# A fused vision-tower block: transposes, sums of squares and the last tile's maximum reordered in the second half

## The chip, the cores and the metric

One core of a Trainium2 chip runs one program. The metric is the device time of one execution in microseconds (us). Three runs of the kernel before took 74.63, 74.69 and 75.2 us, median 74.69. TensorE is called PE, VectorE DVE, ScalarE ACT, GpSimd POOL, SyncE SP (it issues nearly all transfers).

## The reference, cut to what matters

```
h  = concat(cls_tok, patches(x) @ W)             # 16 images x 37 tokens = 592 tokens, D = 256
n  = layernorm(h)
q, k, v, u = split(n @ qkvu_w.T + qkvu_b)        # 8 heads of 32
q, k = rotate(silu(q)), rotate(silu(k))          # [x*cos, x*sin], 37 positions
o  = (q k^T * exp(slope * tril)) v               # inside each image
o  = o * rsqrt(mean(o^2) + 1e-6)
h  = h + (u * o) @ out_w.T + out_b
n2 = layernorm(h)
h  = h + quant_linear(relu(quant_linear(n2, w1, b1)), w2, b2)   # F = 1024
quant_linear(x, w, b): one scale for all of x from max(x); one scale per row of w from max|w|
```

The one maximum over the whole of n2 is what matters here: no quantised product of the feed-forward part can start before the last token's second layernorm is known.

## The kernel before, in words

Every engine has one queue written out by hand, and semaphores (`wait_ge`) order them. Nothing is scheduled by a planner: the order of the work is the order of the calls at the end of each engine's block (ACT L607 to L643, DVE L845 to L902, POOL L430 to L456, PE L1131 to L1210, SP L333 to L361).

The 592 tokens lie in 5 tiles of 128 (the last has 80), and for the attention in 6 groups of 3, 3, 2, 3, 3, 2 images (111, 111, 74, ... tokens); groups 0 to 2 are the first half (296 tokens), 3 to 5 the second. PE first embeds the patches (`embed`, L984). `ln1_stats` (DVE), `inv_sqrt` (POOL, L385) and `ln1_apply` (ACT, L540) normalise a tile, and `transpose_ln1` (PE, L993) turns it; `xT_high` (ACT) and `xT_low` (DVE) split it in two parts. `channel_proj` (PE, six products of 296 columns) makes q, k and u of a half, `value_proj` (six of 256) v of a group, both through `split_product` (L975 to L982, all rows L981). ACT reads q and k with `silu` and u with `gate`. DVE multiplies q and k by sines and cosines (`rotate`, L766) and SP moves the result to another layout (`rotT<-rot`, L351).

Then, for each group p: `scores(p)` (PE, L1036), `mask_scores(p)` (DVE, L786, semaphore em_done), `mix(p)` (PE, L1052, pv_done), `gated(p)` (DVE, L795, y_done), `squares(p)` (ACT, L573, sq_done). For each tile i: `sum_squares(i)` (PE, L1062) sums the squares, its result is scaled by `rms_stat` (DVE, L797, tiles 0 and 1) or `rms_square` (ACT, L596, tiles 2 to 4), POOL takes the inverse root (`rms_scale`), `out_proj(i)` (PE, L1066, two products k = 0 and 1) multiplies by out_w, `residual(i)` (DVE, L803, rows L809) adds. Tile 0 needs groups 0 and 1, tile 1 group 2, and so on to tile 4 with group 5.

After it the second layernorm of each tile: `ln2_sums`, `ln2_moments`, `ln2_eps` (DVE, L813 to L827; `ln2_stats` is the three together), `ln2_scale` and `ln2_moves` (POOL: inverse root, then the shift), `ln2_apply` (ACT; tile 3 on DVE), `transpose_ln2` (PE, L1076), `xh_out` (ACT, L590). `ln2_max` (DVE, L837) takes each token's maximum of h. As the normalisation is increasing, the maximum of n2 is that of (max(h) - mean) * rstd over the tokens. For tiles 0 to 2 POOL computes it (`mx1`, L450 to L454). For tiles 3 and 4 DVE computes `centre` = max - mean, ACT and DVE multiply the identity by it (`diag1`, L640 and L899), and PE multiplies each such diagonal by a broadcast rstd, which spreads the product over all partitions (`spread_max(0)`, L1108); `act_scale(0)` (DVE, L904) reduces all of it and inverts. Then the normalised activations are quantised (L915, L918) and FFN1 (L1225) starts.

The weights of the feed-forward part go a way of their own: `weight_max` (DVE, L738) and `weight_scales` (L741), `scale_weights` (POOL, L414), `weights_round` (ACT, L575), an SP transposing transfer (L355), `sum_weights` (PE, L1098).

PSUM has 8 banks; `acc_order` (L255 to L265) says in which order accumulators are filled and `banks` which bank each has. `acc_slot_free` (L959) waits until the bank's last content is read. Scores use banks 4 to 7, mix banks 2 and 3. `keep_warm` issues products without use.

Of the kernel before, what the change touches and what calls it, by code (L numbers as in the profile page):

```python
# [79 lines left out]
CONSTS = 15  # L80
# [8 lines left out]
ACC_BANKS, ACC_BANKS_LATE = (0, 1, 4, 5, 6, 7), (0, 1)  # L89
# [5 lines left out]
MAX_COLS = (2 * P + T - P * (TT - 1), 2 * P)  # L95
# [9 lines left out]
def vit_block(nc, front, patches, w_qkvu, w_out, w1, w2, early, row, out):  # L105
    ctx = ExitStack()
    with ctx:
# [3 lines left out]
        def sem(name):  # L111
# [58 lines left out]
        mx1 = sb("mx1", [P, TT - 1])  # L170
        centre = sb("centre", [P, 2])
# [3 lines left out]
        diag1, diag2 = sb("diag1", [P, 2, P]), sb("diag2", [P, 2, P])  # L175
# [55 lines left out]
        centre_done, diag1_act, diag1_dve, diag2_done = sem("centre_done"), sem("diag1_act"), sem("diag1_dve"), sem("diag2_done")  # L231
# [5 lines left out]
        winv_done, wround_done, wquant_done = sem("winv_done"), sem("wround_done"), sem("wquant_done")  # L237
# [22 lines left out]
        acc_order += [("v", 1, 2), ("u", 1, 0), ("u", 1, 1), ("ssq", 0), ("out", 0), ("ssq", 1), ("out", 1)]  # L260
        acc_order += [("ln2", 0), ("out", 2), ("ssq", 2)]
        n_late = len(acc_order)
        last_bank = {("out", 3): 5, ("ssq", 3): 6, ("ssq", 4): 4, ("out", 4): 7, ("ln2", 1): 1,
                     ("ln2", 2): 0, ("ln2", 3): 2, ("ln2", 4): 3}
        acc_order += list(last_bank)  # L265
        def by_act(what):

            return what[0] in ("q", "k", "u", "ln2") or what[0] == "ssq" and what[1] >= 2

        banks = [ACC_BANKS[n % 6] if n < n_early else ACC_BANKS_LATE[n % 2] if n < n_late else last_bank[what]  # L270
                 for n, what in enumerate(acc_order)]
# [59 lines left out]
        def _(sp):  # L331
# [33 lines left out]
        def _(pool):  # L365
# [60 lines left out]
            def ln2_scale(lo, hi):  # L426
                pool.wait_ge(ln2_veps, hi)
                inv_sqrt(rstd2[:, lo:hi], veps2[:, lo:hi], P).then_inc(ln2_rstd, 1)

            scale_weights(0)  # L430
            rms_scale(0)
            scale_weights(1)
            def ln2_moves(i, calls):
                n = tok(i)
                pool.wait_ge(ln2_rstd, calls)
# [522 lines left out]
        def _(pe):  # L958
            def acc_slot_free(*what):  # L959
# [6 lines left out]
                elif n >= n_late and banks[n] >= B_OUT:  # L966
                    pe.wait_ge(sq_done, GROUPS)
# [349 lines left out]
```

## Time and profile before

| | |
|---|---|
| median of three runs | 74.69 us |
| the profiled execution | 74.9 us |
| its span (first to last instruction) | 73.1 us, so 1.8 us lie around it |
| PE, DVE, ACT, POOL busy | 66.2, 53.3, 39.6, 33.5 us |

A timeline row is: start (us from the span's start), duration (us), engine, source line, operation, tile written <- tiles read with their shapes, count; in brackets the engine's idle time before it and what ended it. Rows of one kind that touch are merged, and the duration is then that of all. All lines are those of the kernel before.

### The profile page before, as it was taken

The numbers are of one execution on the slowest core, as the hardware profiler recorded it, in microseconds if no ns is written. First come the engines' busy times: TensorE is split into PE (matmuls) and PEld (weight loads), VectorE is DVE, ScalarE is ACT, GpSimd is POOL, SyncE is SP. The second block draws the span as 40 slices with busy tenths as digits, with TensorE's granted clock in tenths as the row PEclk, the third lists the DMA queues.
The fourth block names the chain that finished last, engine by engine and source line by source line (L and its number), as shares of the span: only waits on it lengthen the run. The fifth ranks groups of instructions, "written<-read, shape, count | busy, mean of one in ns | idle before, by whom it ended". The sixth has DMA issues, their size and how long they took to land.

```text
span 73.1 us, 1528 instructions
## 1 busy us (share of the span) xinstructions
PE 66.2 (91%) x541; PEld 50.9 (70%) x543; DVE 53.3 (73%) x128; ACT 39.6 (54%) x76; POOL 33.5 (46%) x81
## 2 busy tenths in 40 slices
PE   2999999999798999999799899999998889889940
PEld 1268688787497999999588696879566354477720
DVE  0064057478791999969996889995996699969970
ACT  3369900859547306626066229534455659999500
POOL 7000199351951049799800399008947680223000
PEclk9999999999999999999999999999999999999999
DMA  0999999999500059928899900390000000000044
GB/s 8 269 392 362 391 318 364 415 408 427 215 4 0 9 115 241 263 59 165 222 222 134 214 3 9 62 212 13 0 0 0 0 9 0 0 0 0 0 166 166
DMA packets 8935, 10.70 MB, mean 146 GB/s; under 512 B 4704, under 2 KB 7520, under 8 KB 8672
## 3 DMA queue, kind: packets, MB, share of 16 engines
q1 hardware_dynamic: 8784, 10.57, 48.9%
q10 hardware_dynamic: 144, 0.04, 0.4%
q8 instruction: 4, 0.07, 0.4%
q14 instruction: 3, 0.02, 0.1%
HBM read 6.53 MB, written 0.61 MB: 98 GB/s over the span
## 4 chain that ended last, share of the span: by engine, by line
PE 43%; DVE 11%; ACT 9%; issue 4%; DVEq 0%; ACTq 0%
PE ps L981 17%; ACT rotT L654 8%; PE ps L1036 7%; PE ps L1071 6%; PE ps L1052 4%; PE ps L1243 4%; DVE y L952 3%; DVE h L809 2%; PE ps L1062 1%; DVE mxh L837 1%; DVE hmx L926 1%; PE ps L1225 1%; PE ps L1094 1%; ACT xn L543 1%; DVE fr L915 1%
## 5 line engine op out<-in xcount | busy, mean ns | idle before, releaser
L988 PE MATMUL ps<-fr,xraw 128*128 128x256 f32 (+1 forms) x36 | 8.4, 379 | 0.0
L973 PE MATMUL ps<-filler 128*128 128x512 bf16 x21 | 6.8, 451 | 1.6 <-POOL filler L366 1.3
L385 POOL TENSOR_TENSOR rstd<-veps,minus_half 128x1 f32<-128x1 f32 (+2 forms) x9 | 5.5, 612 | 5.0 <-DVE veps L691 4.1
L771 DVE TENSOR_TENSOR rot<-act_qk,trig 128x592 f32<-128x592 f32 x8 | 5.9, 780 | 1.6 <-ACT act_qk L562 1.6
L988 PEld LDWEIGHTS ps<-fr,xraw 128*128 128x128 f32 (+1 forms) x36 | 6.2, 177 | 1.1
L988 PE MATMUL ps<-fr 128*128 128x256 f32 x24 | 6.9, 447 | 0.0
L654 ACT ACTIVATE rotT<-ps,deq_relu 128x592 f32<-128x592 f32 x8 | 6.0, 855 | 1.5 <-DVE hmx L926 1.5
L988 PEld LDWEIGHTS ps<-fr 128*128 128x128 f32 x24 | 5.3, 228 | 2.2 <-DMA fr<-front 1.3
L385 POOL TENSOR_TENSOR rrms<-rms,minus_half 128x1 f32<-128x1 f32 x5 | 2.7, 550 | 8.1 <-DVE rms L800 4.3
L683 DVE SCALAR_TENSOR_TENSOR h<-small,ps 128x256 f32<-128x256 f32 (+1 forms) x5 | 2.4, 479 | 5.4 <-PE ps L988 5.4
L392 POOL TENSOR_SCALAR mask<-decay,small 111x296 f32<-111x296 f32 x3 | 3.0, 1029 | 6.8 <-DMA small<-early 6.8
L543 ACT ACTIVATE xn<-h,shift,rstd 128x256 f32<-128x256 f32 (+1 forms) x5 | 3.0, 600 | 5.8 <-POOL shift L399 5.8
L786 DVE TENSOR_TENSOR em<-ps,mask 111x888 f32<-111x888 f32 (+1 forms) x6 | 5.7, 971 | 0.3 <-PE ps L1036 0.2
L419 POOL TENSOR_SCALAR w1s<-w1s,winv 128x256 f32<-128x256 f32 x8 | 5.8, 746 | 0.4 <-DVE winv L748 0.4
L926 DVE TENSOR_REDUCE hmx<-ps 128x1 f32<-128x592 f32 x8 | 5.5, 764 | 0.6 <-PE ps L1225 0.6
L1071 PE MATMUL ps<-wo,y 128*128 128x256 f32 (+1 forms) x20 | 5.5, 396 | 0.3 <-ACT u L568 0.3
L981 PE MATMUL ps<-xT_hi,wq_hi 128*128 128x296 f32 x24 | 5.6, 316 | 0.0
L1225 PE MATMUL ps<-fr,wq 128*128 128x296 f16 x32 | 5.0, 294 | 0.6 <-DVE fr L915 0.2
L411 POOL TENSOR_TENSOR hb<-h,rowb 128x256 f32<-128x256 f32 (+1 forms) x5 | 3.5, 740 | 4.3 <-issue 4.3
L1036 PE MATMUL ps<-rotT 64*111 64x111 f32 (+1 forms) x96 | 5.4, 255 | 0.0
L981 PE MATMUL ps<-xT_hi,wq_lo 128*128 128x296 f32 x24 | 5.3, 300 | 0.0
L981 PE MATMUL ps<-xT_lo,wq_hi 128*128 128x296 f32 x24 | 5.2, 299 | 0.0
(132 smaller groups left out, 152.7 us busy)
## 6 DMA issues: line engine op xcount, KB each, us to landing
rotT<-rot SPq DMA_DIRECT2D x8, 296.0 KB, 4.1
wq<-w_qkvu SPq DMA_DIRECT2D x2, 512.0 KB, 9.3
w1s<-w SPq DMA_DIRECT2D x1, 1024.0 KB, 11.8
w2s<-w SPq DMA_DIRECT2D x1, 1024.0 KB, 13.8
fr<-front SPq DMA_DIRECT2D x1, 768.0 KB, 6.4
xraw<-patches SPq DMA_DIRECT2D x2, 384.0 KB, 7.1
out<-y SPq DMA_DIRECT2D x4, 148.0 KB, 1.8
fr<-front SPq DMA_DIRECT2D x1, 512.0 KB, 4.0
```

What stands on the lines that cost most here:

```text
L385: return nc.gpsimd.tensor_tensor(dst, src, minus_half[0:n, 0:dst.shape[1]], ALU.pow)
L419: nc.gpsimd.tensor_scalar(src, src, winv[:, j:j + 1], MAGIC, ALU.mult, ALU.add).then_inc(wround_done, 1)
L654: nc.scalar.activation(hT[:, ft, :].rearrange("p (a t) -> p a t", a=2), ps[:, b0:b0 + 2, 0:HN], ACT.Relu, bias=deq_relu[:, 1, ft:ft + 1], ...
L771: V.tensor_tensor(rot[:, x, cs, :, hf * HN:(hf + 1) * HN].rearrange("p k (b n) -> p k b n", n=N), act_qk[:, x, :, :].rearrange("p k (b n) ...
L786: V.tensor_tensor(em[0:n, s, :, :, 0:n], ps[0:n, B_SCORE + 2 * s:B_SCORE + 2 * s + 2, 0:NA * GN] .rearrange("p c (a n) -> p c a n", a=NA)[ ...
L926: V.tensor_reduce(hmx[:, col:col + 1], ps[:, b0:b0 + 2, 0:HN], AX_XY, ALU.max).then_inc(hmax_done, 1)
L973: nc.tensor.matmul(ps[:, bank, :], filler[:, 0:P], filler[:, :], start=True, stop=True)
L981: last = nc.tensor.matmul(out_, l, r, start=n == 0, stop=n == len(terms) - 1)
L988: last = nc.tensor.matmul(ps[0:n, acc_bank("tok", i), 0:D], x_k(i, k), wtok_k(k), start=k == 0, stop=k == KF - 1)
L1036: last = nc.tensor.matmul(ps[0:n, B_SCORE + 2 * (p % 2) + c, a * GN:a * GN + n], rotT[rows, 1, a, group(p)], rotT[rows, 0, a, group(p)], s ...
L1071: last = nc.tensor.matmul(ps[0:tok(i), acc_bank("out", i), 0:D], y[:, k, P * i:P * i + tok(i)], wo[:, k, :], start=k == 0, stop=k == KD - 1)
L1225: last = nc.tensor.matmul(ps[:, FFN1_BANK[ft % 4] + hf, 0:HN], w1T[:, KD * ft + k, :], q1[:, k, hf * HN:(hf + 1) * HN], start=k == 0, stop ...
```

## The change

CONSTS falls from 15 to 13 as two constants go. On PE the transpose of tile 3 moves behind projection q(0,0) and that of tile 4 behind k(0,1). The first `channel_proj("u", 1, 0)` is issued ahead of `mix(0)`, the second ahead of `mix(2)`. `sum_squares` of tiles 0 and 2 goes between the two product halves of `out_proj`. `transpose_ln2(0)` goes behind the last `out_proj`. From v(1,2) on every accumulator has a bank written out; sums of squares 0 to 3 lie in the scores' banks 4 and 5, so that `scores(4)` waits until sum 1 is read. ACT reads all sums of squares. The maximum of w1 is taken in two halves, and the first half and one half of w2's come earlier. POOL's inverse roots and shifts of the second layernorm are one per tile, those of tiles 0 and 1 ahead of `rms_scale(2)`. POOL computes the maximum of tiles 0 to 3, and only tile 4 goes through a diagonal; `ln2_apply(3)` goes to ACT, `ln2_apply(4)` to DVE.

```diff
-ACC_BANKS, ACC_BANKS_LATE = (0, 1, 4, 5, 6, 7), (0, 1)
+ACC_BANKS = (0, 1, 4, 5, 6, 7)
+WARM_BANK = 0
-MAX_COLS = (2 * P + T - P * (TT - 1), 2 * P)
+MAX_COLS = (P + T - P * (TT - 1), 2 * P)
...
+        late_bank = {("v", 1, 2): 0, ("u", 1, 0): 1, ("u", 1, 1): 0, ("ssq", 0): 4, ("out", 0): 1, ("ssq", 1): 5,
+                     ("out", 1): 0, ("ssq", 2): 4, ("out", 2): 1, ("ssq", 3): 5, ("out", 3): 0,
+                     ("ssq", 4): 6, ("out", 4): 7, ("ln2", 0): 2, ("ln2", 1): 3, ("ln2", 2): 4, ("ln2", 3): 1,
+                     ("ln2", 4): 5}
+        score_bank_free = {("ssq", 0): 3, ("ssq", 1): 3, ("ssq", 2): 5, ("ssq", 3): 5, ("ssq", 4): 6, ("out", 4): 6}
+        mix_bank_free = {("ln2", 0): GROUPS, ("ln2", 1): GROUPS}
@@ POOL
-            scale_weights(0)
-            rms_scale(0)
-            scale_weights(1)
...
-            rms_scale(1)
-            ln2_scale(0, 1)
-            ln2_moves(0, 1)
-            rms_scale(2)
-            ln2_scale(1, 2)
-            ln2_moves(1, 2)
-            rms_scale(3)
-            rms_scale(4)
-            ln2_scale(2, 3)
-            ln2_moves(2, 3)
-            pool.wait_ge(mxh_done, TT - 2)
+            scale_weights(0, 0, FT)
+            rms_scale(0)
+            scale_weights(1, 0, KD)
+            rms_scale(1)
+            ln2_scale(0)
+            ln2_moves(0)
+            ln2_scale(1)
+            ln2_moves(1)
+            rms_scale(2)
+            rms_scale(3)
+            ln2_scale(2)
+            ln2_moves(2)
+            rms_scale(4)
+            ln2_scale(3)
+            ln2_moves(3)
+            pool.wait_ge(mxh_done, TT - 1)
...
-            ln2_scale(3, TT)
-            ln2_moves(4, 4)
+            ln2_scale(4)
@@ ACT
-            xT_high(3)
             silu(0, 0, 0)
+            xT_high(3)
+            silu(0, 0, 1)
             ln1_apply(4)
-            silu(0, 0, 1)
             silu(1, 0, 0)
+            silu(1, 0, 1)
             xT_high(4)
-            silu(1, 0, 1)
...
-            weights_round(0)
+            weights_round(0, 0)
+            gate(1, 0)
+            weights_round(0, 1)
             squares(0)
             squares(1)
-            gate(1, 0)
+            gate(1, 1)
             squares(2)
-            gate(1, 1)
-            weights_round(1)
+            rms_square(0)
+            rms_square(1)
+            weights_round(1, 0)
+            weights_round(1, 1)
             ln2_apply(0)
             squares(3)
+            rms_square(2)
+            squares(4)
+            ln2_apply(1)
+            rms_square(3)
+            squares(5)
+            rms_square(4)
+            ln2_apply(2)
             xh_out(0)
-            squares(4)
-            rms_square(2)
-            squares(5)
-            rms_square(3)
-            rms_square(4)
-            ln2_apply(1)
             xh_out(1)
-            ln2_apply(2)
             xh_out(2)
-            nc.scalar.activation(diag1[:, 0, :], ident, ACT.Identity, scale=centre[:, 0:1]).then_inc(diag1_act, 1)
-            ln2_apply(4)
+            ln2_apply(3)
+            act.wait_ge(ln2_mv, TT)
+            nc.scalar.activation(mean_diag[0:n, 0:n], ident[0:n, 0:n], ACT.Identity,
+                                 scale=mv2[0:n, TT - 1, 0:1]).then_inc(mean_diag_done, 1)
@@ DVE
+            weight_max(0, 0, FT // 2)
             rotate(0, 0)
...
-            weight_max(0, 0, FT)
+            weight_max(0, FT // 2, FT)
             weight_scales(0)
             rotate(1, 0)
+            weight_max(1, 0, 1)
...
-            weight_max(1, 0, 1)
+            weight_max(1, 1, KD)
             gated(2)
-            rms_stat(0)
-            weight_max(1, 1, KD)
...
-            rms_stat(1)
             ln2_stats(0)
...
             gated(5)
-            ln2_max(1)
             residual(2)
             ln2_stats(2)
+            ln2_max(1)
             residual(3)
-            ln2_sums(3)
-            ln2_max(2)
+            ln2_stats(3)
+            ln2_max(2, 3)
             residual(4)
-            ln2_sums(4)
-            ln2_moments(3)
-            ln2_moments(4)
-            ln2_eps(3, TT)
-            ln2_max(3, 4)
-
+            ln2_stats(4)
+            ln2_max(4)
+            dve.wait_ge(mean_diag_done, 1)
             dve.wait_ge(mxh_done, TT)
-            V.tensor_tensor(centre[:, :], mxh[:, TT - 2:TT], mv2[:, TT - 2:TT, 0], ALU.subtract).then_inc(centre_done, 1)
+            V.scalar_tensor_tensor(out=max_diag[0:n, 0:n], in0=ident[0:n, 0:n], scalar=mxh[0:n, TT - 1:TT],
+                                   in1=mean_diag[0:n, 0:n], op0=ALU.mult, op1=ALU.subtract).then_inc(max_diag_done, 1)
             V.reduce_max(gm[:, 0, 0:1], mx1[:, :], AX_X).then_inc(mx_done, 1)
-            V.tensor_scalar(diag1[0:n, 1, 0:n], ident[0:n, 0:n], centre[0:n, 1:2], None, ALU.mult).then_inc(diag1_dve, 1)
+            ln2_apply(4)
...
-            ln2_apply(3)
@@ PE
+            channel_proj("q", 0, 0)
             transpose_ln1(3)
-            channel_proj("q", 0, 0)
             channel_proj("q", 0, 1)
             channel_proj("k", 0, 0)
+            channel_proj("k", 0, 1)
             transpose_ln1(4)
-            channel_proj("k", 0, 1)
...
             value_proj(1, 2)
+            channel_proj("u", 1, 0)
             mix(0)
             scores(2)
             mix(1)
-            channel_proj("u", 1, 0)
+            channel_proj("u", 1, 1)
             mix(2)
-            channel_proj("u", 1, 1)
+            out_proj(0, range(0, 1))
             sum_squares(0)
-            out_proj(0)
+            out_proj(0, range(1, KD))
...
-            transpose_ln2(0)
-            out_proj(2)
+            out_proj(2, range(0, 1))
+            sum_squares(2)
+            out_proj(2, range(1, KD))
             mix(5)
-            sum_squares(2)
+            sum_squares(3)
             out_proj(3)
-            sum_squares(3)
             sum_squares(4)
             out_proj(4)
+            transpose_ln2(0)
```

In `spread_max(0)` one diagonal product of 80 columns is left, ahead of the transpose of `gm`; before there were the transpose and two diagonal products (128 and 80 columns) behind it. `keep_warm` calls between the last `out_proj` and FFN1 issue 2, 3, 3 and 3 products; before 3, 3, 4 and 4.

## Rows read from the trace of the kernel before

**Rows 1.** Chain of waits: start, duration, engine, line; then page: TensorE's clock, FFN1's products.
```profile
23.36 9.38 PE ps L981 x72
...
PEclk9999999999999999999999999999999999999999
...
L1225 PE MATMUL ps<-fr,wq 128*128 128x296 f16 x32 | 5.0, 294 | 0.6 <-DVE fr L915 0.2
```
**Rows 2.** Timeline, PE and ACT, 19 to 25 us: transposes and first value product.
```profile
19.88 0.41 PE L998 MATMUL ps<-small,xn 128*128 128x128 f32 x2 [0.37 <-ACT xn L543]
22.35 0.60 ACT L543 ACTIVATE xn<-h,shift,rstd 80x256 f32<-80x256 f32 x1 [0.68 <-POOL shift L399]
24.07 0.40 PE L981 MATMUL ps<-wq_hi,xT_hi 128*128 128x256 f32 x2
```
**Rows 3.** Timeline, DVE, 23 to 37 us: rotation, maximum of w1, values, masks.
```profile
23.45 1.46 DVE L771 TENSOR_TENSOR rot<-act_qk,trig 128x592 f32<-128x592 f32 x2 [1.56 <-ACT act_qk L562]
27.43 2.27 DVE L738 TENSOR_REDUCE wmax<-w1s 128x8 f32<-128x2048 f32 x1
32.78 0.42 DVE L777 TENSOR_TENSOR v<-ps,rowb 128x256 f32<-128x256 f32 x1 [0.28 <-PE ps L981]
34.63 2.06 DVE L786 TENSOR_TENSOR em<-ps,mask 111x888 f32<-111x888 f32 x2
```
**Rows 4.** Timeline, DVE and POOL, 38 to 43 us: to the first residual.
```profile
38.22 1.20 DVE L738 TENSOR_REDUCE wmax<-w2s 128x1 f32<-128x1024 f32 x1
39.35 0.29 DVE L795 TENSOR_TENSOR y<-ps,u 128x148 f32<-128x148 f32 x1
40.65 0.55 POOL L385 TENSOR_TENSOR rrms<-rms,minus_half 128x1 f32<-128x1 f32 x1 [4.31 <-DVE rms L800]
42.04 0.48 DVE L809 SCALAR_TENSOR_TENSOR h<-ps,rrms,hb 128x256 f32<-128x256 f32 x1
```
**Rows 5.** Timeline, DVE, ACT, POOL, PE, 48 to 58 us: to the quantised activations.
```profile
48.32 0.41 DVE L837 TENSOR_REDUCE mxh<-h 128x1 f32<-128x256 f32 x1
49.21 0.26 ACT L598 ACTIVATE rms<-ps,rms_eps 128x1 f32<-128x1 f32 x1 [1.17 <-PE ps L1062]
50.19 0.48 DVE L809 SCALAR_TENSOR_TENSOR h<-ps,rrms,hb 128x256 f32<-128x256 f32 x1 [0.85 <-PE ps L1071]
51.58 0.48 DVE L809 SCALAR_TENSOR_TENSOR h<-ps,rrms,hb 128x256 f32<-128x256 f32 x1
52.62 0.26 POOL L436 TENSOR_SCALAR shift<-mv,rstd 128x1 f32<-128x1 f32 x1
52.76 0.47 DVE L809 SCALAR_TENSOR_TENSOR h<-ps,rrms,hb 80x256 f32<-80x256 f32 x1
55.11 0.40 ACT L640 ACTIVATE diag<-small,centre 128x128 f32<-128x128 f32 x1 [0.51 <-DVE centre L894]
55.11 0.26 DVE L899 TENSOR_SCALAR diag<-small,centre 80x80 f32<-80x80 f32 x1
55.20 0.32 PE L1119 MATMUL ps<-small,gm 128*128 128x128 f32 x1 [0.15 <-DVE gm L896]
56.34 0.51 DVE L907 TENSOR_REDUCE gm<-ps 128x1 f32<-128x336 f32 x1 [0.57 <-PE ps L1127]
57.08 0.55 DVE L915 TENSOR_SCALAR fr<-fr,inv 128x592 f32<-128x592 f32 x1
```
**Rows 6.** The fourth rotT transfer: its issue (timeline, SP), its us to landing (DMA issues).
```profile
27.41 1.23 SPq L351 DMA_DIRECT2D rotT<-rot  x1
...
rotT<-rot SPq DMA_DIRECT2D x1, 296.0 KB, 5.1
```
**Rows 7.** Timeline, POOL and ACT: w1 scaled beside a rotation and without, then rounded.
```profile
30.53 1.51 POOL L419 TENSOR_SCALAR w1s<-w1s,winv 128x256 f32<-128x256 f32 x1 [0.37 <-DVE winv L748]
32.47 0.48 POOL L419 TENSOR_SCALAR w1s<-w1s,winv 128x256 f32<-128x256 f32 x1
36.37 1.15 ACT L584 ACTIVATE w1q<-w1s,minus_magic 128x1024 f16<-128x1024 f32 x1 [1.78 <-POOL w1s L419]
```

More of the change, by code:

```diff
@@ L169, in vit_block @@
         mxh = sb("mxh", [P, TT])
-        mx1 = sb("mx1", [P, TT - 1])
-        centre = sb("centre", [P, 2])
+        mx1 = sb("mx1", [P, TT])
         gm = sb("gm", [P, 2, 2])
@@ L174, in vit_block @@
         hmx = sb("hmx", [P, FT + 1])
-        diag1, diag2 = sb("diag1", [P, 2, P]), sb("diag2", [P, 2, P])
+        mean_diag, max_diag, diag2 = sb("mean_diag", [P, P]), sb("max_diag", [P, P]), sb("diag2", [P, 2, P])
         deq = sb("deq", [P, 4, FT + KD])
@@ L573, in squares, with weights_round @@
                 nc.scalar.activation(sq[:, :, group(g)], mixed(g), ACT.Square).then_inc(sq_done, 1)
-            def weights_round(a):
+            def weights_round(a, c):
                 src, dst = ((w1s, w1q), (w2s, w2q))[a]
                 rows = (FT // 2, KD // 2)[a]
-                for c in range(2):
-                    act.wait_ge(wround_done, a * FT + (c + 1) * rows)
-                    cut = slice(c * rows, (c + 1) * rows)
-                    if a == 0:
-                        nc.scalar.activation(dst[:, cut, :], src[:, cut, :], ACT.Identity,
-                                             bias=minus_magic[:, :]).then_inc(wquant_done, 1)
-                    else:
-                        nc.scalar.activation(dst[:, c, :], src[:, c, :], ACT.Identity, bias=minus_magic[:, :],
-                                             accum_out=wsum[:, c:c + 1]).then_inc(wquant_done, 1)
+                act.wait_ge(wround_done[a], (c + 1) * rows)
+                cut = slice(c * rows, (c + 1) * rows)
+                if a == 0:
+                    nc.scalar.activation(dst[:, cut, :], src[:, cut, :], ACT.Identity,
+                                         bias=minus_magic[:, :]).then_inc(wquant_done[0], 1)
+                else:
+                    nc.scalar.activation(dst[:, c, :], src[:, c, :], ACT.Identity, bias=minus_magic[:, :],
+                                         accum_out=wsum[:, c:c + 1]).then_inc(wquant_done[1], 1)
             def xh_out(i):
@@ L963, in acc_slot_free @@
                     pe.wait_ge(*acc_read(last_in_bank(banks[n], n)))
-                if n >= n_late and banks[n] >= B_SCORE:
-                    pe.wait_ge(em_done, GROUPS)
-                elif n >= n_late and banks[n] >= B_OUT:
-                    pe.wait_ge(sq_done, GROUPS)
+                if what in score_bank_free:
+                    pe.wait_ge(em_done, score_bank_free[what])
+                elif what in mix_bank_free:
+                    pe.wait_ge(sq_done, mix_bank_free[what])
             def keep_warm(bank, n):
```

121 lines of the change are left out of this document (55 added, 66 removed).

## The prediction

> **What bounds the kernel now.** I read the chain of waits first, then the timeline, engine by engine, along it. The chain runs through TensorE's projections without a pause: 72 products in 9.38 us from 23.36 us, 0.78 us for each of the 12 projections, and then the scores at 32.74. The granted clock is full in all slices [rows 1]. Just before this block PE stood still 0.37 us for tile 3's normalised activations, with a projection behind the transpose that needed none of them. ACT ended tile 4's at 22.95; only behind that tile's transpose came k(0,1), and the first value product at 24.07 [rows 2].
>
> VectorE is as much on the path from 33 us on. It idles 0.28 us before the second half's second value, until PE has it, and 1.85 us after that value's start it starts the first mask; between them lies only its own work. Earlier it has free room: 1.56 us before the rotation of 23.45 [rows 3]. So work of DVE moved from behind 33 us to that room is time won.
>
> One inverse root started at 40.65 and the first residual at 42.04, behind two maxima of w2 at 1.20 us each: one in front of gated(2), one behind `rms_stat(0)` by the order of the code [rows 4].
>
> At the end DVE idles 0.85 us before the residual of tile 2 at 50.19; ACT reads that tile's sum at 49.21. Then DVE's own queue leads: residual and statistics take 1.39 us (50.19 to 51.58), the last residual starts at 52.76, the diagonals at 55.11, three PE steps from 55.20, the reduction at 56.34, and the quantised activations start at 57.08 [rows 5]. From there to the end of the span at 73.1 are 16.0 us which the change leaves alone. So the change is worth what moves that one start. My terms are arrivals, each an old start less what moved.
>
> **The start.** PE was free at 19.88 - 0.37 = 19.5, and q(0,0) is in front now. Four projections of 0.78 and a transpose end before 22.95, so tile 4's transpose starts at 23.0 and, with k(0,1) done, the values follow at 23.2 instead of 24.07: 0.9 us, and the scores could start at 31.8 [rows 1, 2]. They also need the rotated q and k in their second layout: the fourth such transfer, issued at 27.41, landed 5.1 us later, at 32.5 [rows 6]. The half maximum of w1 is 2.27/2 = 1.14 us; begun at 21.9, when the idle time began, it lets the rotation start at 23.05 instead of 23.45 [rows 3]. With its transfers 0.4 us earlier the scores start at 32.1, 0.6 before the old start.
>
> **DVE to the first mask.** The half maximum in the room (1.14) and the rotations (0.4) win 1.5 us of DVE. Into it goes one maximum of w2, 1.20 us, ahead of the second values, which follow PE 0.9 us earlier anyway: covered by time in which DVE would wait for PE, and up to 1.20 without that cover. The first mask starts at 34.63 - 0.9 = 33.7, with scores(0) done near 33.1: **0.9 us** won [rows 3, 4].
>
> **Masks to the first residual.** gated(2) started 4.72 us behind the first mask, and one w2 maximum still lies between. u(1,0) is now ahead of mix(0) and scores(2), and mask(2) then waits for scores(2) some 0.25 us. gated(2) ends at 33.7 + 4.72 + 0.25 + 0.29 = 39.0. Squares (0.3, sized as that row), ACT's reading of sum 0 (0.26), POOL's root (0.55) and hand-overs bring the residual to 40.5 against 42.04, **1.5 us** won: the second maximum has left this path [rows 3 to 5]. The sum of squares between the two output halves costs PE what it cost ahead of them. Reading sums 0 and 1 costs ACT 2 x 0.26 us, hidden while it waits for POOL's w2, and 0.5 at most if not.
>
> `scores(4)` gets a new wait: sum 1 must be read out of the scores' bank. PE stands about 0.4 us (the reading 0.26 and two hand-overs) at 41.2 with scores(4), out(1) and mix(3) queued behind it, and mask(4) waits for them. DVE is at mask(3), 1.0, and statistics, 0.9, till 42.9, when scores(4) is done at 42.6. So I cost it at nothing; uncovered, 0.4.
>
> DVE's row from the first residual to its idle time at 50.19 - 0.85 = 49.34 is unchanged but for one maximum (0.41) fewer: gated(5) ends at 40.5 + 7.30 - 0.4 = 47.4 [rows 4, 5].
>
> **The tail.** POOL now has the scale and shift of tile 1 ahead of `rms_scale(2)`. Tile 1's statistics end 0.7 us before gated(5), at 46.8; root 0.55, shift 0.26, root 0.55 and hand-overs make 48.3. So what is late next is residual(2), with DVE idle 0.9 us before it; still it is 1.9 us earlier than 50.19. From there DVE does three times residual and statistics (1.3 each where a maximum follows at once), four maxima at 0.4: 3.9 + 1.6 = 5.5 us, to 53.8. Before, the stretch 50.19 to 54.9 took 4.7, with one maximum less and the last two tiles' moments together [rows 5]. The shorter road to a shift costs 0.8 here.
>
> mean_diag is one ACT instruction on 80 x 80: 0.40 at most, the old one on 128 x 128, and 0.26, ACT's shortest row. It runs beside DVE's last maximum (0.4) and costs nothing; where ACT is late with `ln2_apply(3)`, 0.4. max_diag has two SBUF inputs where the old 80 x 80 diagonal had one: from 0.26 to twice that; I take 0.26, the same shape. Three PE steps between 55.20 and 56.34 become two, one of them ahead of the maximum's arrival. The reduction falls from 336 to 208 columns, which saves 0 to 0.19 of 0.51; I take 0.13, as part of it is fixed. From 53.8: max_diag to 54.1, maximum of mx1 to 54.25, PE 54.4 to 55.0 behind its filler products, reduction at 55.0, activations at 55.0 + 0.74 - 0.13 = **55.6** against 57.08 [rows 5]. ln2_apply(4), now on DVE, fits beside PE's steps.
>
> **Sum.** 57.08 - 55.6 = 1.5 us. The profiled execution took 74.9 us, 73.1 of span and 1.8 around it, 0.2 above the median 74.69. Against its own time 73.4, on the median 73.2; I say 73.3. Bounds: the landing (0 to 0.4), the uncovered stall (0 to 0.4), max_diag (0 to 0.26), ACT late (0 to 0.4) and filler products (0.3 either way). Most of it bad, 1.5 becomes 0.5; good, 2.0.
>
> **A rule weighed.** POOL took 1.51 us to scale a w1 row where it met a rotation, 0.48 without one; ACT's last rounding of w1 came behind that, at 36.37 for 1.15 [rows 7]. The second half's rotation starts 1.5 us earlier and now meets the last of POOL's five bias additions, so w1's scaling starts at 30.8 rather than 29.9, where DVE would allow it. With the last rotation in it, it ends at 30.8 + 7 x 0.48 + 1.51 = 35.7, u(1,0)'s reading and the rounding at 37.1, squares(0) at 37.5, and mix(2) waits for that one, due at 37.9. The Trainium skill (GPSIMD Engine Reference, Specifications) says that GpSimd shares its SBUF interfaces with VectorE and contends with DVE instructions that have two SBUF inputs. By that rule, the trace agrees, each further meeting adds about a microsecond to POOL. Rival 2 rests on it.
>
> **The rivals.**
> 1. *The early lead is lost* (0.16): the transfers land no earlier, or w2's maximum pushes the last rotation back, and the first mask is only 0.2 us earlier. For it: the landing at 32.5 was 0.2 before PE came [rows 1, 6]. Against: DVE, not the scores, set the first mask. 0.7 is lost: 74.0.
> 2. *POOL makes ACT late* (0.10): one more scaling meets a rotation, 1.03 us, of which 0.4 is slack; mix(2), gated(2) and the residual move by 0.6: 73.9 to 74.0.
> 3. *The tail takes back more* (0.12): ACT waits at tile 1's shift in front of sum 3 and squares(5), and the sums, roots and transposes behind come too late. For it: three long queues in order. Against: by my count roots 3 and 4 are needed at 49.6 and 52.3 and come at 49.2 and 51.2. 0.8 later: 74.1.
> 4. *Slower: TensorE's clock falls* (0.07). Ahead of FFN1 are 11 filler products for 14, and transposes waiting between. At 1.2 GHz FFN1's 32 products, 5.0 us busy, take up to 5.0 more; half of it hides behind DVE's reductions: 2.5, less 1.5 won, 75.7. It decides as soon as a clock slice after 51 us is below 9; none was [rows 1].
> 5. *No effect* (0.05), through a wait that I don't see: 74.7.
>
> The forecast has 0.50 and its own range 72.7 to 73.9. **Chances.** A measurement of this kernel tells about 1%, 0.75 us, from no change. Faster by more (under 73.94): the forecast and 0.4 of rivals 1 to 3, 0.15: 0.65. Within 1%: 0.27. Slower: rival 4 and a bit: 0.08. The range 72.6 to 74.5 leaves out the slow cases and the luckiest.
>
> **What would show it.** First value product at 23.2; first mask at 33.7 (rival 1: after 34.2); w1's last scaling done before 36 (rival 2: 36.7); residual(0) at 40.5; a PE gap of 0.4 before scores(4), and no idle DVE before mask(4); DVE idle before residual(2), ended by POOL, at 48.3; the last residual near 52.2 (rival 3: 53); the reduction at 55.0, the activations at 55.6, and 16.0 us behind them. The forecast is wrong if that last stretch is not 16.0, or if DVE waits over 0.5 us anywhere between 33 us and gated(2).

## The result, and the profile after

The kernel after took 79.19 us (median of four: 77.6, 78.69, 79.68, 80.2) beside 74.75 us of the kernel before on the same chip: ratio 1.0488, interval [1.0418, 1.0558]. **It is slower by 4.9%.** A ratio here and below compares only the executions within 1.5% of their kernel's fastest; by the medians of all four it would be 5.9%. I had said 73.3 us, 72.6 to 74.5. In three of the four executions the granted TensorE clock fell for a while (mean 0.956 to 0.978), in the profiled one, 77.6 us, it did not. That one has a span of 75.8 us, so 1.8 us lie around it, as before.

The page of the profiled execution: the clock, and one group of DVE; then the same group in the page of the kernel before.

```profile
PEclk9999999999999999999999999999999999999999
...
L780 DVE TENSOR_TENSOR rot<-act_qk,trig 128x592 f32<-128x592 f32 x8 | 9.6, 1237 | 0.2 <-ACT act_qk L566 0.2
...
L771 DVE TENSOR_TENSOR rot<-act_qk,trig 128x592 f32<-128x592 f32 x8 | 5.9, 780 | 1.6 <-ACT act_qk L562 1.6
```

Eight rotations have a mean of 1.24 us, in the kernel before 0.78. The timeline of DVE and then of POOL, from 28 us to the first mask (columns as in the rows of before):

```profile
28.42 0.85 DVE L780 TENSOR_TENSOR rot<-act_qk,trig 128x592 f32<-128x592 f32 x1 [0.17 <-ACT act_qk L566]
29.20 4.48 DVE L780 TENSOR_TENSOR rot<-act_qk,trig 128x592 f32<-128x592 f32 x1
33.60 1.21 DVE L747 TENSOR_REDUCE wmax<-w2s 128x1 f32<-128x1024 f32 x1
34.73 0.74 DVE L786 TENSOR_TENSOR v<-ps,rowb 128x256 f32<-128x256 f32 x2
35.39 1.45 DVE L780 TENSOR_TENSOR rot<-act_qk,trig 128x592 f32<-128x592 f32 x2
36.76 2.06 DVE L795 TENSOR_TENSOR em<-ps,mask 111x888 f32<-111x888 f32 x2
...
28.60 1.26 POOL L411 TENSOR_TENSOR hb<-h,rowb 80x256 f32<-80x256 f32 x1
29.85 0.48 POOL L419 TENSOR_SCALAR w1s<-w1s,winv 128x256 f32<-128x256 f32 x1
30.31 0.48 POOL L419 TENSOR_SCALAR w1s<-w1s,winv 128x256 f32<-128x256 f32 x1
...
32.58 0.47 POOL L419 TENSOR_SCALAR w1s<-w1s,winv 128x256 f32<-128x256 f32 x1
33.03 0.99 POOL L419 TENSOR_SCALAR w1s<-w1s,winv 128x256 f32<-128x256 f32 x1
```

One rotation took 4.48 us. It began while POOL was at its last bias addition, and then seven of the eight w1 scalings ran at their usual 0.48 us, back to back. Only the eighth was longer, 0.99, and the rotation ended inside it. POOL came straight out of the additions into the scalings because w1's scales were ready: with half of the maximum taken early they were done at 28.26, in the kernel before at 30.43 (a reciprocal of 0.20 at 30.23). The rotation was issued first, at 29.20, and the first scaling only at 29.85; seven scalings went ahead of it all the same.

TensorE's timeline shows what waited for it:

```profile
22.93 0.47 PE L981 MATMUL ps<-wq_hi,xT_hi 128*128 128x256 f32 x2
...
31.82 1.81 PE L1038 MATMUL ps<-rotT 64*111 64x111 f32 x32 [0.15 <-issue]
35.19 0.50 PE L981 MATMUL ps<-wq_hi,xT_hi 128*128 128x256 f32 x2 [1.56 <-DVE v L786]
...
37.93 0.30 PE L1054 MATMUL ps<-em,v 111*32 111x111 f32 x4 [0.95 <-issue]
...
44.18 1.03 PE L1038 MATMUL ps<-rotT 64*111 64x111 f32 x16 [1.54 <-issue]
...
46.19 1.03 PE L1038 MATMUL ps<-rotT 64*111 64x111 f32 x16 [0.44 <-ACT rms L601]
```

The first product and the first scores come when I said (22.93 for 23.2, 31.82 for 32.1). Then PE stands 1.56 us for an accumulator that DVE has not read, 0.95 for the masked scores, and 1.54 before `scores(3)`. The last wait is for the second half's rotated q and k: rotate(1,1) ran only at 35.39, and the fourth of their transfers, issued at 37.5, took 6.6 us to land, until 44.1. In the kernel before that transfer took 5.5 us (issued at 35.37, landed at 40.83). It took 6.6 to 6.7 us in the five kernels where the transposing transfer of w1 is issued 0.9 to 1.2 us behind it (this one, e2, e5, e6, e9), and 5.5 to 5.8 in the kernel before and all the other traced ones, where that one follows after 2.0 to 3.3 us. No run changed this distance alone. The rest of the way, DVE's timeline:

```profile
43.11 0.48 DVE L812 SCALAR_TENSOR_TENSOR h<-ps,rrms,hb 128x256 f32<-128x256 f32 x1 [1.07 <-POOL rrms L385]
...
52.93 0.48 DVE L812 SCALAR_TENSOR_TENSOR h<-ps,rrms,hb 128x256 f32<-128x256 f32 x1 [0.64 <-POOL rrms L385]
...
56.44 0.47 DVE L812 SCALAR_TENSOR_TENSOR h<-ps,rrms,hb 80x256 f32<-80x256 f32 x1
...
58.19 0.30 DVE L895 SCALAR_TENSOR_TENSOR max_diag<-small,mxh,mean_diag 80x80 f32<-80x80 f32 x1
...
59.20 0.38 DVE L907 TENSOR_REDUCE gm<-ps 128x1 f32<-128x208 f32 x1 [0.25 <-PE ps L1127]
...
59.81 0.55 DVE L915 TENSOR_SCALAR fr<-fr,inv 128x592 f32<-128x592 f32 x1
```

The activations start at 59.81, 2.73 us behind the 57.08 of [rows 5]. From there to the end of the span are 16.0 us, as before, and the profiled executions differ by 77.6 - 74.9 = 2.7 us. So the whole loss of this execution lies ahead of that start.

### The profile page after: what moved, and what is told of

It reads as the page before. It is cut to its first block, busy times and chain, and to the rows that moved or that the text cites. A ratio compares the mean times of both kernels' runs of the same rounds, so it can differ in the third digit from the quotient of the medians.

```text
span 75.8 us, 1516 instructions
## 1 busy us (share of the span) xinstructions
PE 65.1 (86%) x536; PEld 49.9 (66%) x538; DVE 56.6 (75%) x127; ACT 39.8 (53%) x78; POOL 32.6 (43%) x80
## 4 chain that ended last, share of the span: by engine, by line
PE 67%; DVE 10%; ACT 10%; issue 8%; POOL 1%; DVEq 0%; ACTq 0%; POOLq 0%
PE ps L988 19%; PE ps L981 15%; ACT rotT L663 7%; PE ps L1073 7%; PE ps L973 5%; PE ps L1038 5%; PE ps L1054 4%; PE ps L1243 3%; DVE rot L780 3%; PE ps L1064 3%; DVE y L952 3%; PE ps L998 2%; DVE wmax L747 2%; PE ps L1083 1%; DVE hmx L926 1%
## 5 line engine op out<-in xcount | busy, mean ns | idle before, releaser
L385 POOL TENSOR_TENSOR rstd<-veps,minus_half 128x1 f32<-128x1 f32 (+1 forms) x10 | 5.9, 588 | 9.2 <-DVE veps L830 5.2
L780 DVE TENSOR_TENSOR rot<-act_qk,trig 128x592 f32<-128x592 f32 x8 | 9.6, 1237 | 0.2 <-ACT act_qk L566 0.2
L973 PE MATMUL ps<-filler 128*128 128x512 bf16 x18 | 6.1, 462 | 1.6 <-POOL filler L368 1.3
L1038 PEld LDWEIGHTS ps<-rotT 64*111 64x111 f32 (+1 forms) x96 | 4.7, 163 | 3.1 <-issue 3.1
L1073 PE MATMUL ps<-wo,y 128*128 128x256 f32 (+1 forms) x20 | 6.1, 409 | 0.0
L572 ACT ACTIVATE u<-ps,small 128x296 f32<-128x296 f32 x4 | 2.0, 508 | 7.0 <-PE ps L981 7.0
L411 POOL TENSOR_TENSOR hb<-h,rowb 128x256 f32<-128x256 f32 (+1 forms) x5 | 4.0, 841 | 3.8 <-issue 3.8
```

What stands on the lines that cost most here:

```text
L385: return nc.gpsimd.tensor_tensor(dst, src, minus_half[0:n, 0:dst.shape[1]], ALU.pow)
L411: nc.gpsimd.tensor_tensor(hb[0:tok(i), i, :], h[0:tok(i), i, :], rowb[0:tok(i), R_OB - R_VB:R_OB - R_VB + D], ALU.add).then_inc(hb_done, 1)
L780: V.tensor_tensor(rot[:, x, cs, :, hf * HN:(hf + 1) * HN].rearrange("p k (b n) -> p k b n", n=N), act_qk[:, x, :, :].rearrange("p k (b n) ...
L973: nc.tensor.matmul(ps[:, bank, :], filler[:, 0:P], filler[:, :], start=True, stop=True)
L1038: last = nc.tensor.matmul(ps[0:n, B_SCORE + 2 * (p % 2) + c, a * GN:a * GN + n], rotT[rows, 1, a, group(p)], rotT[rows, 0, a, group(p)], s ...
L1073: last = nc.tensor.matmul(ps[0:tok(i), acc_bank("out", i), 0:D], y[:, k, P * i:P * i + tok(i)], wo[:, k, :], start=k == 0, stop=k == KD - 1)
```

## The experiments

Three theories. **Starved rotation:** POOL's row of scalings keeps DVE's rotation from memory, and all else follows. **Another part:** one of the moved pieces (start order, banks, tail) is to blame, and the long rotation is only met on the way. **The clock:** what is lost beyond 2.7 us is TensorE at half clock.

Executions start some tenths of a microsecond apart. Where I compare arrivals between kernels I count from DVE's low half of x for tile 2, which no edit touches (start at 18.78 before, 18.49 after, 18.10 in e1), and say "counted from tile 2".

**e1, POOL waits for the first rotation pair.** All of the change, and one wait.

```diff
+            pool.wait_ge(rot_done, 6)
             scale_weights(0, 0, FT)
```

> The changed kernel with one wait more: POOL starts scaling w1 only when the first rotation of the second half (rotate(1,0), both instructions) is done. Theory A (the second rotation instruction, 4.48 us instead of 0.77, was held off by POOL's unbroken row of w1 scalings over the SBUF port they share): both rotations take 0.7 to 0.8 us, the first mask starts near 33.7 to 34.2 instead of 36.76, and the time is 73.0 to 74.2 us, under the kernel before. Rival B (the rotation is slow for another reason: the tables or act_qk being read, the rotT transfers, ACT): the long instruction stays and the time stays near 77.6 or more. Rival C (the new order is slow even without the long rotation: banks, the wait of scores(4), the tail): rotation short, time 74.7 or more.

Measured: 73.47 us (seven runs, 73.2 to 73.76), ratio 0.9892 [0.985, 0.9934]. Timeline of DVE, then POOL:

```profile
28.80 1.30 DVE L781 TENSOR_TENSOR rot<-act_qk,trig 128x592 f32<-128x592 f32 x1
...
31.82 0.85 DVE L781 TENSOR_TENSOR rot<-act_qk,trig 128x592 f32<-128x592 f32 x1
...
33.29 2.06 DVE L796 TENSOR_TENSOR em<-ps,mask 111x888 f32<-111x888 f32 x2
...
48.65 0.48 DVE L813 SCALAR_TENSOR_TENSOR h<-ps,rrms,hb 128x256 f32<-128x256 f32 x1 [0.64 <-POOL rrms L385]
...
55.53 0.55 DVE L916 TENSOR_SCALAR fr<-fr,inv 128x592 f32<-128x592 f32 x1
...
30.21 0.49 POOL L419 TENSOR_SCALAR w1s<-w1s,winv 128x256 f32<-128x256 f32 x1 [0.73 <-DVE rot L781]
...
32.03 1.60 POOL L419 TENSOR_SCALAR w1s<-w1s,winv 128x256 f32<-128x256 f32 x1
```

The rotation that took 4.48 takes 1.30 (it starts in the middle of a bias addition, of 1.28 us here), POOL loses 0.73 us, and the kernel is 5.7 us faster than the kernel after by the medians. One wait turns the change from 4.9% slower to 1.1% faster than before. Another part as the main cause is out.

**e2, the kernel before with w1's maximum in two halves, and nothing else.**

```diff
-                dve.wait_ge(wmax_done, (1, 3)[a])
+                dve.wait_ge(wmax_done, (2, 4)[a])
...
+            weight_max(0, 0, FT // 2)
...
-            weight_max(0, 0, FT)
+            weight_max(0, FT // 2, FT)
```

> The kernel before with one part of the change alone: the maximum of w1 in two halves, the first ahead of rotate(0,0). Theory A: the scales come 1.1 us earlier, POOL goes from its bias additions straight into the w1 scalings while rotate(1,0) wants to start, one rotation instruction takes about 3 to 4.5 us, and the time is 76 to 78 us: this part alone carries the loss. Rival B or C: rotations stay at 0.8 us and the time is 74 to 74.7.

Measured: 80.88 us median (76.77, 79.57, 82.19, 84.17; the granted clock 1.0 in the fastest, 0.894 to 0.956 in the others). Timeline, POOL and DVE:

```profile
28.65 4.53 DVE L771 TENSOR_TENSOR rot<-act_qk,trig 128x592 f32<-128x592 f32 x1 [0.39 <-ACT act_qk L562]
...
32.50 1.03 POOL L419 TENSOR_SCALAR w1s<-w1s,winv 128x256 f32<-128x256 f32 x1
```

The first rotation of this pair took 4.53 us. It had started 0.05 us into POOL's last bias addition, and that addition and seven scalings went ahead of it. So this one edit starves a rotation in the old kernel too; the rest of the change is not needed for it. The one execution at full clock, 76.77, is 2.3 us over the 74.51 of the kernel before; what the others lose beyond that came with a lower clock.

**e3, all of the change with w1's maximum whole again.**

```diff
-                dve.wait_ge(wmax_done, (2, 4)[part])
+                dve.wait_ge(wmax_done, (1, 3)[part])
...
-            weight_max(0, 0, FT // 2)
...
-            weight_max(0, FT // 2, FT)
+            weight_max(0, 0, FT)
```

> The changed kernel with that part undone: the maximum of w1 whole, in its old place, all else as changed. Theory A: rotate(1,0) starts just ahead of POOL's first scaling as it did before, no rotation over 1 us, time 73.3 to 74.5. Rival C: 75 or more with short rotations. Rival B: the long rotation stays.

Measured: 75.63 us median (74.65, 75.35, 75.91, 76.46), ratio 1.0111 [1.0027, 1.0194]. Page and timeline:

```profile
PEclk9999999999999999999999955999999999999998
...
21.09 1.46 DVE L780 TENSOR_TENSOR rot<-act_qk,trig 128x592 f32<-128x592 f32 x2
...
21.11 1.48 POOL L399 TENSOR_SCALAR shift<-mv,rstd 80x1 f32<-80x1 f32 x1
...
23.28 0.36 PE L997 MATMUL ps<-small,xn 80*128 80x80 f32 x2 [1.18 <-ACT xn L547]
...
29.95 1.51 POOL L419 TENSOR_SCALAR w1s<-w1s,winv 128x256 f32<-128x256 f32 x1 [0.37 <-DVE winv L757]
```

The rotations of the second half are short again (0.74, 0.77, 1.00, 0.76) and it is POOL that waits in its scalings, twice: 1.51 here and 1.59 later, as in [rows 7]. The cause holds, my time does not: I expected 73.3 to 74.5, and even the two executions at full clock took 74.65 and 75.35. The rows show where some of it went. Without the half maximum in front the first rotations start at 21.09, and POOL's shift for tile 4 of the first layernorm, one column wide, lasts 1.48 us beside them; in e1, where the half maximum runs then, it lasts 0.26. ACT's `ln1_apply(4)` waits for that shift and PE for ACT, 1.18 us, and the first mask comes 16.66 us behind tile 2, in e1 15.19. In the new start order the half maximum also keeps the rotations off POOL. The profiled execution lost more: PE stood 0.62 us before 41.00 and 0.44 before 43.01, and the clock was 0.50 from 43 to 46 us.

**e5, POOL pauses in the middle of its row.**

```diff
-            scale_weights(0, 0, FT)
+            scale_weights(0, 0, FT // 2)
+            pool.wait_ge(rot_done, 6)
+            scale_weights(0, FT // 2, FT)
```

> The changed kernel; POOL scales four rows of w1, waits for rotate(1,0) to end, and scales the other four. Theory A (the rotation is held off for as long as POOL's row of scalings has no pause): the long rotation instruction ends when the first four are done, near 31.7 instead of 33.68, so it lasts 2.5 to 2.7 us instead of 4.48, and the time is about 75.7 us. A rival, that the rotation is slow by itself and POOL's work beside it only coincidence: 4.5 us as before, and POOL's second four start only at 33.7.

Measured: one execution, 78.65 us at a mean clock of 0.952. Timeline, DVE and POOL:

```profile
28.82 2.67 DVE L782 TENSOR_TENSOR rot<-act_qk,trig 128x592 f32<-128x592 f32 x1
...
29.47 0.48 POOL L419 TENSOR_SCALAR w1s<-w1s,winv 128x256 f32<-128x256 f32 x1
...
30.84 0.99 POOL L419 TENSOR_SCALAR w1s<-w1s,winv 128x256 f32<-128x256 f32 x1
```

Four scalings in the row instead of eight, and the rotation took 2.67 instead of 4.48 us: 1.81 less for four scalings of 0.46 to each next start, 1.84. **The rotation's length is the length of POOL's row.** Again only the last of the row is long. The time of 75.7 that I expected was missed. The clock was 0.50 from 43 to 48 us; how much of the miss is the clock's, this one execution can't tell.

**e6, the wait ahead of the last bias addition instead.**

```diff
+                if i == TT - 1:
+                    pool.wait_ge(rot_done, 6)
```

> The changed kernel; POOL's last bias addition (hb of tile 4) waits for rotate(1,0), and the scalings follow behind it. Theory A: nothing of POOL meets rotate(1,0) in its second half, both its instructions take 0.7 to 0.8 us (2.1 us for the two with the wait ahead of the scalings alone), the first mask comes up to 0.6 us earlier than there; time 72.8 to 73.5 us. Rival: what is won on DVE is taken by the landing of the rotT transfers and w1's later scaling, time 73.4 to 74.

Measured: 77.68 us median (74.64, 77.08, 78.28, 79.0). Timeline, DVE and POOL; then the busy times by microsecond: window, length, PE, PEld, DVE, ACT, POOL, clock, DMA share, GB/s.

```profile
31.92 2.63 DVE L782 TENSOR_TENSOR rot<-act_qk,trig 128x592 f32<-128x592 f32 x1
...
30.70 0.48 POOL L421 TENSOR_SCALAR w1s<-w1s,winv 128x256 f32<-128x256 f32 x1
...
33.91 1.60 POOL L421 TENSOR_SCALAR w1s<-w1s,winv 128x256 f32<-128x256 f32 x1
...
41.00:42.00 1.00, 0.04 (x1) 0.00 (x0) 0.48 (x1) 0.00 (x0) 1.00 (x2) 1.00 0.26 14
42.00:43.00 1.00, 0.28 (x5) 0.31 (x7) 0.00 (x1) 0.00 (x0) 1.00 (x2) 1.00 0.71 154
43.00:44.00 1.00, 1.00 (x17) 0.80 (x13) 0.00 (x0) 0.00 (x0) 0.63 (x1) 0.66 1.07 240
44.00:45.00 1.00, 0.99 (x5) 0.90 (x4) 0.92 (x1) 0.00 (x0) 0.00 (x0) 0.50 0.01 1
...
49.00:50.00 1.00, 1.00 (x17) 0.57 (x16) 0.48 (x1) 0.00 (x0) 0.00 (x0) 0.50 1.12 215
```

A miss that taught most. The first pair is short (0.87, 0.76), but the next rotation met POOL's row and took 2.63 us. Starvation moved by one. Whoever shifts one of the two rows chooses which rotation is hit. And the clock: PE did nothing from 41 to 42 and little to 43, then the granted clock went to 1.2 GHz (0.50) and stayed there to 50. The one execution of the four at nearly full clock (0.998) took 74.64.

**e9, filler products in two of PE's waits.** The starved rotation stays as it is (4.50 us here).

```diff
             scores(1)
+            keep_warm(B_TR, 8)
...
+            pe.wait_ge(em_done, 2)
+            keep_warm(6, 7)
             scores(3)
```

> The changed kernel, rotation starved as it is, with products without use in PE's two long idle stretches (8 behind scores(1), 7 ahead of scores(3)). Theory D (the spread of 77.6 to 80.2 us of the changed kernel is TensorE's clock, which falls to its lower level in some executions behind these idle stretches): the granted clock is 1.00 in all runs, they lie together at 77.3 to 77.8, and the loss that is left, some 3 us, is the starved rotation alone. Rival: the spread stays, its cause is another; or the filler products themselves make PE late and the time is over 78.

Measured: 77.79 us (77.39 to 78.04), ratio 1.0399 [1.0326, 1.0473], and a clock of 1.0 in all four. Timeline of PE:

```profile
33.96 1.90 PE L973 MATMUL ps<-filler 128*128 128x512 bf16 x8
...
42.84 1.67 PE L973 MATMUL ps<-filler 128*128 128x512 bf16 x7
44.54 1.03 PE L1038 MATMUL ps<-rotT 64*111 64x111 f32 x16
```

The spread is gone. This separates the two losses: 3.0 us over before (74.76 on this chip) with the starved rotation alone, and 79.19 - 77.79 = 1.4 us of the median for the clock. The two medians come from different chips, on which the kernel before took 74.75 and 74.76.

**e10, e1 with the old order of transposes at the start.**

```diff
+            pool.wait_ge(rot_done, 6)
...
-            channel_proj("q", 0, 0)
             transpose_ln1(3)
+            channel_proj("q", 0, 0)
...
-            channel_proj("k", 0, 1)
             transpose_ln1(4)
+            channel_proj("k", 0, 1)
```

ACT's `silu(0, 0, 0)`, `silu(0, 0, 1)` and `silu(1, 0, 1)` go back to their old places with them.

> The changed kernel with POOL's wait ahead of the scalings (73.47 us in its run) and the order of PE and ACT up to tile 4's transpose as before the change. By my sum the new order at the start is worth 0.4 to 0.9 us at the first mask: 73.9 to 74.3 us. Rival: DVE's half maximum and the landing of the transfers set the pace and the order of the transposes is worth nothing: 73.4 to 73.6.

Measured: 74.21 us (ten runs), ratio 0.992 [0.9878, 0.9962] to a before of 74.76.

**e15, the kernel before with the halved maximum and POOL's wait.**

```diff
+            pool.wait_ge(rot_done, 6)
             scale_weights(0)
...
-                dve.wait_ge(wmax_done, (1, 3)[a])
+                dve.wait_ge(wmax_done, (2, 4)[a])
...
+            weight_max(0, 0, FT // 2)
...
-            weight_max(0, 0, FT)
+            weight_max(0, FT // 2, FT)
```

> The kernel before with only w1's maximum in two halves, the first in the idle time ahead of the rotations (as in e2), and POOL waiting for the first rotation pair of the second half (rot_done 6) ahead of its w1 scalings (as in e1). It splits the gain of e1 (ratio 0.989) into this part and all the rest of the change. If the gain of e1 is mostly the early half maximum, this run gives 0.985 to 0.994 (73.6 to 74.3 us), rotations under 1.4 us and the first mask some 0.3 to 0.6 earlier against the start of the projections. If the rest of the change (start order, sums between the halves, the tail) carries it, this run gives 0.995 to 1.003. e10 (the old start order) gave 0.992, so the two are near each other; above 1.005 would say that a rotation was starved all the same.

Measured: 74.78 us (twelve runs), ratio 1.0019 [0.9983, 1.0056]. Timeline of DVE:

```profile
29.08 1.99 DVE L772 TENSOR_TENSOR rot<-act_qk,trig 128x592 f32<-128x592 f32 x2 [0.42 <-ACT act_qk L563]
31.66 0.42 DVE L778 TENSOR_TENSOR v<-ps,rowb 128x256 f32<-128x256 f32 x1 [0.59 <-PE ps L983]
...
34.25 2.06 DVE L787 TENSOR_TENSOR em<-ps,mask 111x888 f32<-111x888 f32 x2
```

DVE has 1.1 us more room ahead of the rotation and loses it again: 0.42 us waiting for ACT, 0.57 because the pair takes 1.99 us instead of 1.42 (its first rotation meets a bias addition), and 0.28 more in waiting for PE before the values (0.59 for 0.31). The first mask stands where it stood before, 15.88 us from tile 2, before 15.85. In the old order the halved maximum is worth nothing with the wait, and without it it brings the loss of e2. The start of the activations counted from tile 2, one execution each: before 38.30, e15 38.32, e10 37.95, e1 37.43. By this the rest of the change gives 0.35 us and the start order 0.52. The ratios share it out otherwise: 0.8% for e10 and 1.1% for e1, with intervals that overlap. So the sum of the two is shown, and its division is not. Nor do the parts add up one by one: the halved maximum that does nothing in e15 is missed in e3.

**e11, POOL's row laid into the gaps between rotations.** Four bias additions, wait for six rotations, three scalings, wait for eight, five scalings, the last addition.

```diff
-            scale_weights(0, 0, FT)
+            pool.wait_ge(rot_done, 6)
+            scale_weights(0, 0, 3)
+            pool.wait_ge(rot_done, 8)
+            scale_weights(0, 3, FT)
+            bias_add(TT - 1)
```

> The changed kernel with POOL kept out of both rotations of the second half: three w1 rows scaled between them, five behind the second, tile 4's bias addition last. Theory A: all rotation instructions take 0.73 to 0.77 us whatever the phase, no execution above 74, and, with rotate(1,0) 0.65 us shorter than with the plain wait (73.47 us), 72.8 to 73.4 us. Rival: the rotation is not on the path beside the landing of rotT, the time is again 73.4 to 73.6. Against both: w1 is scaled later, ACT's rounding delays squares(0), mix(2) waits, 73.8 or more.

Measured: 73.12 us, ratio 0.9822 [0.9753, 0.9891]. The four rotations take 0.87, 0.76, 0.77, 0.77 and no scaling is long.

**e12, e13, e14: what is late next.** e12 is e11 with `rms_scale(2)` ahead of `ln2_scale(1)`, and ACT's `ln2_apply(1)` behind `squares(5)`. e13 is e11 with sum 1 in bank 0, so that `scores(4)` waits for sum 0 only. e14 has both.

```diff
+            rms_scale(2)
             ln2_scale(1)
             ln2_moves(1)
-            rms_scale(2)
...
-                    pe.wait_ge(acc_read_act, read_value("ssq", 1))
+                    pe.wait_ge(acc_read_act, read_value("ssq", 0))
```

> As e11_pool_in_gaps, and POOL's rms_scale(2) goes ahead of tile 1's scale and shift, ACT's ln2_apply(1) behind squares(5). If the 0.64 us for which DVE waits for that root before residual(2) is on the path: 0.4 to 0.6 us less than e11. Rival: what follows (tile 1's transpose, the later roots) takes it back, no difference.

> As e11_pool_in_gaps, with sum of squares 1 in bank 0 instead of the scores' bank 5, so that scores(4) waits for the reading of sum 0 alone. I costed that PE stall (0.44 us) at nothing since DVE's mask(4) would not wait for it: then no difference from e11, and the stall merely moves to out(1). Rival: it is on the path, 0.2 to 0.4 us less, and fewer executions with a lower clock.

> e11, e12 and e13 together. The sum of their differences: 72.2 to 73.0 us if both tails count, the e11 time if neither does.

Measured: e12 73.16 us, 0.9855 [0.9787, 0.9924]; e13 73.0, 0.9792 [0.9724, 0.986]; e14 72.4, **0.972 [0.9661, 0.9779]**. Neither step is told apart from e11 alone. Both together are 0.7 us under it by the medians, though the two intervals overlap. The traces say more, one execution each. In e12 the wait before residual(2) is gone, and the activations start 0.65 us earlier than in e11, counted from tile 2. In e13 the stretch from residual(0) to residual(2) is 7.70 us for 8.21; but the fourth transfer of its first half took 5.6 us to land for e11's 5.15, gated(0) waited 0.61 us for 0.15, and the lead was gone. Timeline of DVE in e14:

```profile
42.97 1.08 DVE L802 TENSOR_TENSOR em<-ps,mask 111x888 f32<-111x888 f32 x1
...
47.63 0.47 DVE L819 SCALAR_TENSOR_TENSOR h<-ps,rrms,hb 128x256 f32<-128x256 f32 x1
...
54.65 0.55 DVE L922 TENSOR_SCALAR fr<-fr,inv 128x592 f32<-128x592 f32 x1
```

Neither the fifth mask nor the residual of tile 2 has a wait in front of it now. This version beats both kernels: 1.9 us under before, 6.8 under after.

## Why the prediction was wrong

**The step that failed** is the first half of "DVE to the first mask": a half maximum in DVE's room, costed as time won. The half fits there, as said. What I did not follow is what it releases. Counted from tile 2, w1's scales are ready 1.9 us earlier in the kernel after (9.77 us for 11.65), 1.4 of it with the half maximum alone (e15, 10.29). POOL, which in the old kernel waits for them, then goes from its bias additions into eight back-to-back scalings while rotate(1,0) is under way. I had costed that rotation at its old length; one of its two instructions took 4.48 us for 0.77, and the first mask came 2.4 us later than before where I had forecast 0.9 us earlier. I asked of DVE's faster work what DVE wins, and not whom it wakes.

**The rule weighed** was read in one direction. I saw POOL's 1.51 us beside a rotation [rows 7], POOL being the one that waits, placed the scalings at 30.8 "where DVE would allow it", and made rival 2 of it, POOL late. The other direction had no row in the trace of before, no term in the sum and no bound in the range. A bound was at hand: a whole row of POOL, 8 x 0.48 = 3.8 us, which is the size of what came (4.48 - 0.77 = 3.7). The Trainium skill (SBUF — State Buffer, Who interferes with whom) says that the shared pair of ports is an exclusive lock held for a whole instruction by whichever came first, and that the order of issue decides who blocks. Had I weighed that sentence, the other direction would have been a rival. The trace agrees that one of the two stands still; it differs in order and in length, for the rotation started at 29.20, ahead of the first scaling at 29.85, and was held off over the rest of a bias addition and seven scalings, not over one instruction.

**A sign that kept silent.** The forecast was to be wrong if DVE waited over 0.5 us anywhere between 33 us and gated(2). In the kernel after it waits nowhere in that stretch: a rotation that is held off counts as busy. Only the length of the instruction shows it, 4.48 us, or the mean of the group, 1237 ns for the 780 of the kernel before.

**Rival 4** (the clock) named a loss that came, in another place. The clock fell in three executions of four, for a median of 1.4 us. Of those three there is no trace. The fillers of e9, in PE's waits near 34 and 43 us, ended it, and in the traces of e2, e3, e5 and e6 the clock fell between 38 and 44 us, not at FFN1. In the profiled execution of the kernel after no slice was low.

Point by point, with the starvation taken out (e1), gains counted from tile 2, mine in brackets:
- First value product 0.86 us (0.9). Right.
- First mask 0.66 (0.9). DVE has no idle time from the rotation at 28.80 to it, so its own row sets it, as forecast, and that row holds a rotation of 1.30 us for 0.77. In e11, where none is held, the first mask is 0.94 earlier. The landing of rival 1 was late (PE stood 0.49 us before the scores of 31.76; the fourth transfer, issued at 26.20, landed at 31.7), but DVE did not wait for it.
- residual(0) 0.94 (1.5). mask(2) waited 0.28 for `scores(2)`, as said (0.25), but gated(0) waited 0.21 for PE, for which I had no term; with the later mask gated(2) ended 0.64 late. From there to the residual it took 1.46 us (1.5).
- DVE's row done, ahead of residual(2), 0.65 (1.9). **The stall before `scores(4)` was costed at nothing.** It was 0.44, as said, and it reached DVE: mask(4) waited 0.19, so "no idle DVE before mask(4)" was false. mask(5) waited 0.28 and gated(5) 0.31 as well. In e13, without the stall, the first wait is gone and these two are still there (0.22 and 0.31), while residual(0) to residual(2) is 0.51 us shorter than in e11. So the stall is worth about half a microsecond, and the lateness of residual(0) as much again.
- residual(2) 0.86 (1.9). The wait is there, 0.64 us (0.9), ended by POOL's root for tile 2, as said. It stands at 48.65 for 48.3, but this execution began 0.7 us ahead: counted from tile 2 it is 1.0 us late.
- From residual(2) to the activations 6.88 us, before 6.89. I had 7.3. The tail gives and takes the same, which is 0.4 us better than my sum; rival 3 did not happen. max_diag took 0.30 (0.26), the reduction 0.38 (0.51 less 0.13).
- Activations 0.87 (1.5), and 16.0 us behind them. Right. That e1 reaches 55.53 where I wrote 55.6 is luck: this execution began 0.7 us ahead of the one of before, and a term that was 0.4 too dear made up for part of the 1.0 that came late.

So with the wait of e1 the change was worth 0.8 to 1.0 us (ratio, medians), not 1.5, at the edge of what can be measured. With no rotation held at all it was worth 1.2 to 1.3 (e11), near the forecast. In the kernel after, the first mask is 3.08 us behind e1's, counted from tile 2; 0.78 of it is won back by residual(0), in waits that vanish; and the late landing before `scores(3)` adds 1.59 by residual(2). Sum 3.89 us, which is the difference at the activations.

## What to carry to other kernels

When a faster step fires a semaphore earlier, follow the engine that waits on it and ask what it will now run beside. Where VectorE reads two inputs from SBUF, bound the wait by the whole length of a back-to-back row on GpSimd, and the other way round GpSimd's wait by the VectorE instructions in a row: here the shift and the scalings that met a pair of rotations lost 1.0 to 1.2 us. If it hurts, a wait that holds the row until the VectorE instruction is through costs tenths of a microsecond and can be worth several microseconds.

## What the runs showed of the hardware that was not expected

- A VectorE instruction with two SBUF inputs (0.77 us alone) lasted, held off by a row of GpSimd instructions, 4.48 us (eight scalings), 4.53 (eight), 2.67 (four) and 2.63 us (met in mid-row), in the kernel after, e2, e5 and e6. In each of the four the row's last scaling, and only that, was longer (0.99, 1.03, 0.99, 1.60).
- Who wins is not settled. A rotation that started 0.24 us into a scaling in e1 got through behind it (0.85 us), one 0.09 into it in e3 (1.00), one 0.30 into it in e6 was held off to the end of the row, and one that started 0.05 us into a bias addition in e2 was held off over it and seven scalings. A fine difference of phase may decide, but by these four it is not the phase alone; no run varied it by itself.
- TensorE's clock fell to 1.2 GHz in the middle of kernels whose PE is busy 88 to 89% of the span, behind short waits (0.62 and 0.44 us in e3, 1.7 us out of two in e6), and not in every execution of the same kernel: the kernel after, 86% busy with waits of 1.56 and 1.54 us, kept 1.0 in one of four and had 0.956 in another. With its waits filled by 8 and 7 products it stayed at 2.4 GHz in all four.
